# A fused MLP with its second layer token-major and LayerNorm per partition, and wave sums made in row groups

### Which function is being tuned?

```python
def _L1_conv_ref(x, w1, w2, ff_w0, ff_b0, ff_w1, ff_b1, ln_g, ln_b):
    ...
    def _layer_norm(h, g, b):                      # over the 128 channels of a token
        mu = jnp.mean(h, axis=-1, keepdims=True)
        var = jnp.mean(jnp.square(h - mu), axis=-1, keepdims=True)
        return (h - mu) * jax.lax.rsqrt(var + LN_EPS) * g + b
    ...
    h = _forward_fourier(x, w1, w2)                # xx + xy: inverse real FFTs of 16 mixed modes along rows and columns
    h1 = jax.nn.relu(jnp.einsum('bmni,ih->bmnh', h, ff_w0) + ff_b0)     # 128 -> 512
    h2 = jnp.einsum('bmnh,ho->bmno', h1, ff_w1) + ff_b1                 # 512 -> 128
    return _layer_norm(h2, ln_g, ln_b)
...
x = x + _L1_conv_ref(_gn(x), ...)                  # the next layer starts with group statistics of this x
```

### Which lines change?

The second layer's matmuls take 128 tokens of `h1` as weights and `w1c` as the moving operand, so that tokens lie on partitions; LayerNorm's variance then comes from `bn_stats` and `bn_aggr` on DVE for each partition, and the variance matmul, the square and the two full-width Ln and Exp are gone (Ln and Exp now work on 4 numbers per partition). The residual input is no longer transposed; GpSimd adds `ln_b` to it and adds the normalised result, and that sum is transposed on PE and copied out by ACT. The tiles are software-pipelined over five steps, all loops are unrolled, and stores are issued from SP. The wave stage multiplies each 32-mode block by itself, 128 result columns at a time, on its own 32 partitions (`PARTS` is 32) and into its own PSUM bank, with all loads issued at once; `waves` is now stored column by column. In the diff, removed lines of `mlp` (shown above) are left out.

```diff
--- before.py
+++ after.py
@@ -736,61 +736,57 @@
 def waves_along_rows(nc, number, mixed, inverse4, waves):
-    quads, ahead = COLS // 4, 8
+    groups, slots, ahead = 4, 4, 8
+    steps = COLS // (groups * slots)
     with ExitStack() as ctx:
         m = Scope(nc, ctx, f"wr{number}")
-        inv = m.sb("inv", [128, 4, 128])
-        fs = m.sb("fs", [128, 2, ahead, CH])
-        p_w = [m.ps(f"p_w{b}", [128, 4, 128]) for b in range(8)]
+        inv = m.sb("inv", [128, groups, 128])
+        fs = m.sb("fs", [128, steps, slots, CH])
+        p_w = [m.ps(f"p_w{b}", [128, slots, 128]) for b in range(2 * groups)]
         inv_loaded = m.sem("inv_loaded")
-        loaded = [m.sem(f"loaded{p}") for p in range(2)]
+        loaded = [m.sem(f"loaded{t}") for t in range(steps // 2)]
         made, even_read, odd_read = m.sem("made"), m.sem("even_read"), m.sem("odd_read")
         block = ctx.enter_context(nc.Block())
-        chunks = quads // ahead
-        view = mixed.rearrange("n k c -> (n k) c").rearrange("(t q p) c -> t p q c", q=ahead, p=128)
+        view = mixed.rearrange("n k c -> (n k) c").rearrange("(t s p) c -> t p s c", s=2 * slots, p=128)
         @block.sync
         def _(sp):
             sp.dma_start(inv[:, :, :], inverse4).then_inc(inv_loaded, 16)
-            def load(t, p):
-                if not early(t):
-                    sp.wait_ge(made, (t - 1) * ahead)
-                sp.dma_start(fs[:, p], pick(view, t)).then_inc(loaded[p], 16)
-            in_pairs(sp, chunks, load)
+            for t in range(steps // 2):
+                sp.dma_start(fs[:, 2 * t:2 * t + 2].rearrange("p a s c -> p (a s) c"), view[t]).then_inc(loaded[t], 16)
         @block.tensor
         def _(pe):
             pe.wait_ge(inv_loaded, 16)
-            def chunk(t, p):
-                pe.wait_ge(loaded[p], uses(t, p) * 16)
-                for q in range(ahead):
-                    if not (isinstance(t, int) and t == 0):
-                        pe.wait_ge((even_read, odd_read)[q % 2], (t - 1) * (ahead // 2) + q // 2 + 1)
-                    pe.matmul(p_w[q][:, :, :].rearrange("p a b -> p (a b)"), fs[:, p, q, :],
-                              inv[:, :, :].rearrange("p a b -> p (a b)"), start=True, stop=True).then_inc(made, 1)
-            in_pairs(pe, chunks, chunk)
-        def reader(eng, odd, copy, is_read):
-            def chunk(t, p):
-                for q in range(odd, ahead, 2):
-                    eng.wait_ge(made, t * ahead + q + 1)
-                    copy(waves[:, :, bass.ds((t * ahead + q) * 4, 4)].rearrange("c r n -> c n r"),
-                         p_w[q][:, :, :]).then_inc(is_read, 1)
-            in_pairs(eng, chunks, chunk)
+            for t in range(steps):
+                pe.wait_ge(loaded[t // 2], 16)
+                if t >= 2:
+                    pe.wait_ge(even_read, 2 * (t - 1))
+                    pe.wait_ge(odd_read, 2 * (t - 1))
+                for s in range(slots):
+                    for g in range(groups):
+                        part = slice(g * PARTS, (g + 1) * PARTS)
+                        mm = pe.matmul(p_w[t % 2 * groups + g][:, s, :], fs[part, t, s, :], inv[part, g, :],
+                                       start=True, stop=True)
+                        if s == slots - 1:
+                            mm.then_inc(made, 1)
+        def columns(t, g):
+            return waves[:, t * slots * groups:(t + 1) * slots * groups].rearrange("c (s g) r -> c g s r", g=groups)[:, g]
         @block.vector
         def _(dve):
-            reader(dve, 0, dve.tensor_copy, even_read)
+            for t in range(steps):
+                for g in range(0, groups, 2):
+                    dve.wait_ge(made, t * groups + g + 1)
+                    dve.tensor_copy(columns(t, g), p_w[t % 2 * groups + g][:, :, :]).then_inc(even_read, 1)
         @block.scalar
         def _(act):
-            reader(act, 1, lambda out, in_: act.activation(out, in_, ACT.Copy), odd_read)
+            for t in range(steps):
+                for g in range(1, groups, 2):
+                    act.wait_ge(made, t * groups + g + 1)
+                    act.activation(columns(t, g), p_w[t % 2 * groups + g][:, :, :], ACT.Copy).then_inc(odd_read, 1)
 def mlp(nc, half, x1, mixed_y, inverse_y, waves, prepared, ident, x2, stats):
@@ -798,210 +794,238 @@
...
+    w0, w1c, b0, vec_rows, eps = prepared
+    b1_row, g_row, b_row = (vec_rows[:, i, :] for i in range(3))
     tiles = ROWS // 2 // HALVES
     first_tile = half * tiles
...
+    blocks, groups = HIDDEN // 128, BANK // 128
     x1v = x1[half * 128:(half + 1) * 128].rearrange("(t r) (h p) c -> t p (r h) c", r=2, p=128)
     quadv = mixed_y[half * 128:(half + 1) * 128].rearrange("n k c -> (n k) c").rearrange("(t p) c -> t p c", p=128)
     with ExitStack() as ctx:
         m = Scope(nc, ctx, f"ml{half}")
         inv = m.sb("inv", [128, 2, BANK])
         fs = m.sb("fs", [128, 2, CH])
...
+        xs = m.sb("xs", [128, 4, groups, CH])
+        xb = m.sb("xb", [128, 2, groups, CH])
+        h = m.sb("h", [128, 2, BANK])
         h1 = m.sb("h1", [128, blocks, BANK])
...
+        y = m.sb("y", [128, 2, groups, CH])
+        y_stats = m.sb("y_stats", [128, groups, 6])
+        moments = m.sb("moments", [128, 2, groups, 2])
+        rstd = m.sb("rstd", [128, 2, groups])
+        z = m.sb("z", [128, 2, groups, CH])
+        x2t = m.sb("x2t", [128, 2, groups, CH])
+        x2s = m.sb("x2s", [128, 3, BANK])
         p_h = m.ps("p_h", [128, BANK])
         p_1 = [m.ps(f"p_1{b}", [128, BANK]) for b in range(blocks)]
...
+        p_2 = m.ps("p_2", [128, groups, CH])
+        p_x = m.ps("p_x", [128, groups, 128])
         inv_loaded = m.sem("inv_loaded")
...
+        x_loaded = [m.sem(f"x_loaded{p}") for p in range(4)]
         f_loaded = [m.sem(f"f_loaded{p}") for p in range(2)]
...
+        stored = [m.sem(f"stored{p}") for p in range(3)]
+        inverted, summed, first_made, rest_made = (m.sem(s) for s in ("inverted", "summed", "first_made", "rest_made"))
+        relu_act, relu_dve, second, biased = (m.sem(s) for s in ("relu_act", "relu_dve", "second", "biased"))
+        bn_step, spread, logged, rooted = (m.sem(s) for s in ("bn_step", "spread", "logged", "rooted"))
+        normal, x_biased, added = m.sem("normal"), m.sem("x_biased"), m.sem("added")
+        x_turned, copied, counted = m.sem("x_turned"), m.sem("copied"), m.sem("counted")
         block = ctx.enter_context(nc.Block())
...
+        def exists(t):
+            return 0 <= t < tiles
         @block.sync
         def _(sp):
+            def load(t):
+                if t >= 4:
+                    sp.wait_ge(x_biased, t - 3)
+                sp.dma_start(xs[:, t % 4], x1v[t]).then_inc(x_loaded[t % 4], 16)
+            def load_quad(q):
+                if q >= 2:
+                    sp.wait_ge(inverted, 2 * q - 2)
+                sp.dma_start(fs[:, q % 2, :], quadv[q]).then_inc(f_loaded[q % 2], 16)
+            load_quad(0)
             sp.dma_start(inv[:, :, :], inverse_y).then_inc(inv_loaded, 16)
...
+            load_quad(1)
+            for t in range(3):
+                load(t)
+            for n in range(tiles + 3):
+                if exists(n + 3):
+                    load(n + 3)
+                if n % 2 == 0 and exists(n + 4):
+                    load_quad(n // 2 + 2)
+                if exists(n - 3):
+                    t = n - 3
+                    sp.wait_ge(copied, t + 1)
+                    sp.dma_start(x2[:, (t + first_tile) * BANK:(t + first_tile + 1) * BANK],
+                                 x2s[:, t % 3, :]).then_inc(stored[t % 3], 16)
+            for p in range(3):
+                sp.wait_ge(stored[p], 16 * ((tiles - p + 2) // 3))
         @block.tensor
         def _(pe):
             def invert(t):
...
+                pe.wait_ge(f_loaded[t // 2 % 2], (t // 4 + 1) * 16)
+                pe.wait_ge(summed, t)
+                pe.matmul(p_h[:, :], fs[:, t // 2 % 2, :], inv[:, t % 2, :], start=True, stop=True).then_inc(inverted, 1)
+            def hidden(t, b):
+                pe.wait_ge(summed, t + 1)
+                if b == 0:
+                    pe.wait_ge(relu_dve, t)
+                elif t >= 1:
+                    pe.wait_ge(relu_act, (t - 1) * (blocks - 1) + b)
+                mm = pe.matmul(p_1[b][:, :], w0[:, b * 128:(b + 1) * 128], h[:, t % 2, :], start=True, stop=True)
+                mm.then_inc(first_made if b == 0 else rest_made, 1)
+            def project(t):
+                pe.wait_ge(relu_dve, t + 1)
+                pe.wait_ge(relu_act, (t + 1) * (blocks - 1))
+                pe.wait_ge(biased, t)
+                for j in range(groups):
+                    for b in range(blocks):
+                        mm = pe.matmul(p_2[:, j, :], h1[:, b, j * 128:(j + 1) * 128], w1c[:, b, :],
+                                       start=b == 0, stop=b == blocks - 1)
+                mm.then_inc(second, 1)
+            def turn(t):
+                pe.wait_ge(added, t + 1)
```

(197 more changed lines are left out.)

54 lines of the change are left out of this document (2 added, 52 removed).

### Where does the old version spend its time?

One profiled execution on the slowest core, in us unless ns is written; L12 is line 12 of the kernel. 1 busy time (PEld: TensorE's weight loads), 2 busy tenths in 40 slices (PEclk: granted clock), 3 DMA queues, 4 the chain that ended last, 5 costly groups with the idle time before them and its releaser, 6 DMA issues. The chain is left out here.

```text
span 5689.9 us, 105079 instructions
## 1 busy us (share of the span) xinstructions
PE 4931.8 (87%) x33952; PEld 3267.2 (57%) x33952; DVE 3320.7 (58%) x8740; ACT 3161.6 (56%) x6559; POOL 1805.2 (32%) x1388
## 2 busy tenths in 40 slices
PE   6999999999999986579998999987466676999982
PEld 5777777777777762434443444431123365989882
DVE  7878878778778873233333433330788821555564
ACT  1888888888888840234444444433355521555552
POOL 1666666666666620200000000000455500222221
PEclk8999999999999997889999999999799858999995
DMA  6222222222222259421111211126598819999982
GB/s 270 71 70 72 71 69 72 71 69 72 72 69 72 72 162 384 152 67 62 59 59 56 63 61 59 59 78 232 176 274 270 252 34 365 324 331 339 335 270 61
DMA packets 836440, 821.37 MB, mean 144 GB/s; under 512 B 65609, under 2 KB 705666, under 8 KB 827138
## 3 DMA queue, kind: packets, MB, share of 16 engines
q1 hardware_dynamic: 815954, 762.90, 43.4%
q0 software_dynamic: 13312, 41.96, 1.8%
q10 hardware_dynamic: 6720, 10.76, 0.5%
HBM read 607.69 MB, written 207.68 MB: 143 GB/s over the span
## 5 line engine op out<-in xcount | busy, mean ns | idle before, releaser
L299 POOL TENSOR_TENSOR at_bias<-at_tri,at_mask 128x1024 f32<-128x1024 f32 x512 | 1204.8, 2375 | 749.8 <-DVE at_neg_max L460 739.2
L409 ACT ACTIVATE at_probs<-at_neg_s,at_neg_max 128x256 f32<-128x256 f32 x2048 | 895.3, 503 | 0.1
L460 DVE CUSTOM_DVE_ANT_0 at_neg_s<-at_p_s,at_bias 128x256 f32<-128x256 f32 x2048 | 744.1, 420 | 47.3 <-PE at_p_s L333 47.3
L344 PE MATMUL at_p_t<-all_ident,at_probs 128*128 128x128 f32 x4096 | 628.2, 276 | 0.3 <-ACT at_probs_t L401 0.2
L1706 PE MATMUL dw_p_conv<-dw_xw,dw_wts 128*128 128x128 f32 x4096 | 507.7, 276 | 109.0 <-DMA dw_wts<-patch_w 59.7
L344 PEld LDWEIGHTS at_p_t<-all_ident,at_probs 128*128 128x128 f32 x4096 | 484.0, 141 | 136.6 <-issue 84.6
L1706 PEld LDWEIGHTS dw_p_conv<-dw_xw,dw_wts 128*128 128x128 f32 x4096 | 478.6, 190 | 127.6 <-issue 126.9
L899 PE MATMUL ml_p<-ml_h,l_w 128*128 128x512 f32 x1024 | 484.4, 596 | 1.6 <-DVE ml_h L966 1.6
L868 POOL DMA_DIRECT2D x<-ml_x2s x128 | 69.1, 539 | 1302.3 <-DVE ml_x2s L981 1302.3
L468 DVE COPY at_probs_t<-at_p_t 128x512 f32<-128x512 f32 x512 | 352.5, 689 | 203.5 <-PE at_p_t L344 203.5
L915 PE MATMUL ml_p<-ml_h,l_w1s 128*128 128x512 f32 x1024 | 469.2, 601 | 1.3 <-DVE ml_normed L974 1.3
(11 more groups left out here) (211 smaller groups left out, 9641.0 us busy)
## 6 DMA issues: line engine op xcount, KB each, us to landing
dw_wts<-patch_w SPq DMA_DIRECT2D x256, 512.0 KB, 8.1
dw_xw<-planes SPq DMA_DIRECT2D x128, 528.0 KB, 6.2
sp_xs<-x SPq DMA_DIRECT2D x128, 512.0 KB, 9.8
planes<-pw_plane SPq DMA_DIRECT2D x128, 264.0 KB, 4.6
in_xs<-in_x_dram SPq DMA_DIRECT2D x32, 1024.0 KB, 7.7
at_xs<-in_x_dram SPq DMA_DIRECT2D x256, 128.0 KB, 2.4
at_kvs<-in_L_conv_kv_x_dram SPq DMA_DIRECT2D x256, 128.0 KB, 2.5
at_mask<-in_L_conv_mask_bias_dram SPq DMA_DIRECT2D x256, 128.0 KB, 3.3
```

The costliest lines, as they stand in the source:

```text
L299: pool.tensor_tensor(bias[:, n % 2, part], tri[:, part], mask[:, n % 4].unsqueeze(1).broadcast_to((128, 4, COLS)), ALU.add).then_inc(maske ...
L344: mm = pe.transpose(p_t[h % 2][:, kh, qh * 128:(qh + 1) * 128], probs[:, h, qh, kh * 128:(kh + 1) * 128], ident[:, :])
L409: e = act.activation(probs[:, h, qh, :], neg_s[:, n % 2, h, qh, :], ACT.Exp, bias=neg_max[:, n % 2, i:i + 1], scale=-1.0)
L460: t = dve.tensor_tensor_reduce(neg_s[:, n % 2, h, qh, :], p_s[h][:, qh, :], bias[:, n % 2, i, :], -1.0, 3.0e38, ALU.add, ALU.min, neg_max[ ...
```

### What were the times without the change?

| | before |
|---|---|
| time, median of 3 runs (lowest to highest) | 5703.55 us (5700.68 to 5707.51) |
| the profiled execution: time / span | 5691.55 / 5689.9 us |
| busy share of the span: PE, PEld, DVE, ACT, POOL | 87%, 57%, 58%, 56%, 32% |
| stretch 2540 to 3130 us (tiles of the first half): PE busy | 572.89 of 590 us |
| stretch 3200 to 3780 us (tiles of the second half): PE busy | 580.00 of 580 us |
| the same stretch: DVE, ACT, POOL busy | 217.86, 269.71, 32.93 us |
| the same stretch: PE instructions, granted TensorE clock | 1493, 1.00 |

### Faster or slower?

Faster: a run takes 3.7% less time than it did.

The changed kernel takes 5492.69 us (median of 4 runs, 5482.33 to 5499.24) against 5702.11 us, a ratio of 0.963 with a 95% interval of 0.9613 to 0.9647. The profiled execution of the changed kernel, the slowest of its four, took 5499.24 us, and that of the kernel before 5691.55 us, faster than all of its other runs; the two traces so lie 192 us apart and not 209.

A forecast was written before the change was run, and what follows sets the result against it. The prediction took PE to bound both MLP and wave stage. It summed 65 us from MLP tiles and 52 from the wave stage, less 10 for the pipeline ends, to 107 us gained: 5597 us, range 5565 to 5640.

The forecast's parts named there:

- PE bounds both parts before: MLP tiles and wave stage: PE busy throughout, DVE and ACT less than half in the MLP; wave stage 115.2 against 66 us.
- the direction: Whole kernel: faster by over 0.2%, chance 0.92; within 0.2%, chance 0.02.
- DVE, ACT and POOL fit under PE: MLP tile: new work of about 6, 3.5 and 3 us fits under PE's 8.68, perhaps 8.8 us.
- The forecast's way to end slower: MLP: serial chain through second layer, DVE, ACT, DVE, POOL sets a 10.2 us tile; 5770 us; chance of slower 0.06.
- The price of the split second layer: MLP tile: 32 instructions at 0.124 us, 3.97 us in place of 3.44, so 0.53 us more.
- The removed variance: MLP tile: dropping two variance instructions and PE's wait for the square saves 1.12 us.
- The tile rounded up: MLP: 9.27 - 1.12 + 0.53 = 8.68, perhaps 8.8 us a tile; 128 tiles give back 60 to 75 us.
- The wave stage: Wave stage: 1024 row-group instructions at 0.05 to 0.07 us, copies 44 us on DVE; gives back 45 to 60 us.
- The three terms in the prediction's sum: Whole kernel: 65 us from MLP tiles, 52 from the wave stage, minus 10 for the ends of the halves.
- The end of each half: End of each MLP half: the longer pipeline costs some 5 us.
- The sum: Whole kernel: 65 + 52 - 10 = 107 us gained, so 5597 us.

### Why was the prediction wrong?

**The main cause of the measured outcome.** In the MLP, PE sets the pace, and a tile lasts about as long as the instructions written for PE. The change shortened a tile from 9.32 to 8.30 us, 131 us over 128 tiles. 0.86 us of that is the two 512-column instructions of the variance matmul: put back as a matmul that nothing waits for, they made the tile 9.16 us and the kernel 5602.1 us against 5492.7. The rest shows in a tile of the kernel before, here one of 9.26 us, from its second layer to that of the next (start us, us, engine, line, operation, count):

```profile
2652.05 3.65 PE L915 MATMUL ml_p<-ml_h,l_w1s 128*128 128x512 f32 x8
2655.54 1.02 PE L899 MATMUL ml_p<-ml_h,l_w 128*128 128x512 f32 x2
2656.48 1.13 PE L888 MATMUL ml_p_var<-ml_sq,l_mean_of 128*128 128x512 f32 x2
2657.44 2.74 PE L899 MATMUL ml_p<-ml_h,l_w 128*128 128x512 f32 x6
2660.02 1.02 PE L882 MATMUL ml_p_h<-ml_inv,ml_fs 128*128 128x512 f32 x2
2660.88 0.60 PE L907 MATMUL ml_p_x<-all_ident,ml_xs 128*128 128x128 f32 x4
2661.31 3.66 PE L915 MATMUL ml_p<-ml_h,l_w1s 128*128 128x512 f32 x8
```

Without waits eight such instructions hold PE for 3.44 us, so the twenty of a tile and the four transposes fill 20 x 0.43 + 0.43 = 9.03 us. The tiles have a mean of 9.32 us over the four of a loop turn, so 0.29 us of it were waits, though the view of the second half calls PE busy for 580.00 of 580 us. PE's wait for the square gave 0.2 us (that wait alone taken out of the old kernel: tile 9.12 us, 5670.9 against 5694.4) and the loops 0.06 (written out in the old kernel: 9.27 us). The split second layer costs 0.14 us (as 512 columns again, for the time alone: 8.17 us, 5477.0). 0.86 + 0.2 + 0.06 - 0.14 = 0.98 of the 1.02 us. The remainder is at the old second layer, whose eight instructions held PE for 2655.54 - 2652.05 = 3.49 us in place of 3.44, also with the square's wait gone and also with the loops written out. Its first matmul starts 0.05 to 0.10 us after DVE has read the PSUM bank that it overwrites; that it waits for this is likely, but no run took that wait out. So the deeper pipeline had at most 0.3 us a tile to hide in the old stream. Whether the new tile could keep its 8.30 us without it, no run tried. The two wave stages give another 70 us, from 63 and 64 to 29 us each; moved alone into the old kernel the new stage shrank both by the same amount.

**That PE bounds both parts before, and the direction: right.** PE was busy in the whole of the stretch from 3200 to 3780 us, and in the changed kernel a matmul put in and a second layer made shorter each moved the tile by their own length, 0.86 and 0.14 us.

**That DVE, ACT and POOL fit under PE: right.** They were forecast at about 6, 3.5 and 3 us of a tile and measured 5.3, 3.2 and 2.5. The forecast's way to end slower, a serial chain through second layer, DVE, ACT, DVE and POOL of 10.2 us, didn't set the time, since each tile's chain is spread over later tiles.

**The price of the split second layer: wrong, and the largest miss.** The prediction took 507.7 / 4096 = 0.124 us for a 128-column instruction from the depthwise stage and 0.43 us for a 512-column one from the difference of two lines, so the split seemed to cost 0.53 us a tile. The first is busy time divided by count, the second a distance between starts. A group's busy time holds the last instruction's tail (recorded length 0.27 us, start to start 0.11), which overlaps with what comes next; in groups of 16 that adds about 0.01 us to each. From start to start most instructions of the depthwise stage lie 0.111 to 0.112 us apart too. Measured start to start after the change, 32 instructions take 3.57 us, 0.112 each, and the split costs 0.14 us. The difference of 0.39 us over 128 tiles is 50 us. It alone moves the forecast from 5597 to 5547 us, below the range's lower end of 5565.

**The removed variance: nearly right, from the same kind of number.** Its price of 143.9 / 128 = 1.12 us a tile is busy time divided by count as well, and holds the tail. Measured, the two instructions and the wait for the square gave 0.86 + 0.2 = 1.06 us, so this term was 8 us too large, while the 0.05 us of wait at the old second layer, 6 us in all, was put at nothing.

**The tile rounded up: wrong by choice.** The terms gave 8.68 us; "perhaps 8.8" and a middle of 65 us threw away another 10 us. The tile before was taken from two neighbours at 9.27 us where the mean over the four of a loop turn is 9.32, which is 7 us more.

**The wave stage: right in mechanism, too dear in price.** The forecast saw from the attention's scores that row groups overlap (0.072 us for 256 columns), but put half as many columns at 0.05 to 0.07 us where 40.1 / 1024 = 0.039 us was measured. So it forecast 45 to 60 us back and 70 came. The three terms in the prediction's sum can be checked one by one: 1024 instructions took 40.1 us of PE, not 51 to 72; 64 copies took 39.9 us of DVE, near the forecast 44; and it is the copies that PE now waits for, some 0.2 of each 2.55 us. With the old strided layout and row groups kept, the stage took 43.4 us in place of 28.7 and PE waited 1.08 us of each 2.25. So of the 35 us a half, the row groups gave about 20 and the layout, added to them, about 15. Issuing all loads at once was not tried apart, but in the first wave stage of the kernel before PE ran its 128 instructions in 57.32 us without a gap, so it had no load to wait for once begun. The Trainium skill, page "TensorE: Matmul & The Clock Gate", section "Measured speedup vs the span model", lists four row tiles of 32 rows and 512 columns at 3.07 times the speed. Here, with 128 columns in fp32, 64 instructions, two steps of 32, were recorded in 2.37 us, 0.037 each with the start and tail of the steps counted in; 0.112 / 0.037 = 3.0 is near the page's figure. But inside a step 16 instructions start in 0.45 us, one each 0.028 us, and 0.112 / 0.028 = 4.0 is above it.

**The end of each half: wrong in sign.** The longer pipeline was charged 5 us a half. What the MLP stretches hold beside their 64 tiles went from 618.5 - 64 x 9.325 = 21.7 (tile times to three places, from means over 20 and more tiles) to 550.9 - 64 x 8.303 = 19.5 us in the first half and from 30.9 to 28.8 in the second. The longer pipeline does cost something: PE waits 4.75 us for POOL at its end, and from the start of the last second layer to the issue of the last store it is 3024.41 - 3013.63 = 10.8 us where it was 3117.92 - 3108.72 = 9.2. But the next stage's loads follow the last store sooner, as the timelines of the end of the first half show, the changed kernel first:

```profile
3022.63 1.12 PE L897 MATMUL ml_p_x<-all_ident,ml_x2t 128*128 128x128 f32 x4 [4.75 <-POOL ml_x2t L1022]
...
3024.41 0.33 SPq L862 DMA_DIRECT2D x<-ml_x2s  x1
...
3027.40 0.34 SPq L754 DMA_DIRECT2D wr_inv<-in_inverse_rows_dram  x1
```

And the kernel before:

```profile
3117.92 0.54 POOL L868 DMA_DIRECT2D x<-ml_x2s  x1 [7.29 <-DVE ml_x2s L981]
3126.47 0.35 SPq L754 DMA_DIRECT2D wr_inv<-in_inverse_rows_dram  x1
```

From the last store's issue to the next stage's first load it was 8.55 us with the store issued by POOL and is 2.99 us with the store issued by SP. No run moved the store alone, so that the issuing queue is the reason is argued, not shown.

**The sum.** 131 (forecast 65) + 70 (forecast 52) + 4 (forecast -10) = 205 us, the 204.7 of the changed stretches. All three terms fell short of what came, so the misses added up; only the variance's price erred the other way.

### What carries over to other kernels?

Where PE is busy throughout a stage, price a change by the distance from one instruction's start to the next, for both sides of the comparison, and never set a busy time divided by a count against such a distance. A busy share of 100% can still hold waits, here 0.29 of 9.32 us a tile; the starts show them. A matmul that exists only to sum or spread over partitions costs its full length there, here 0.86 us, while turning the operands, so that the sum runs along the free axis, cost 0.14 us. After row groups have made the matmuls cheap, look at the copies out of PSUM next: their layout gave about 15 of the 35 us of each wave stage.

### What did the runs show of the hardware?

- 32 fp32 matmul instructions of 128 columns, each with weights of its own, take 0.112 us each start to start, against 0.43 / 4 = 0.107 us for the same columns in instructions of 512. The 0.19 us weight loads are almost wholly hidden in both.
- Four row groups of 32 partitions passed 128-column instructions at 0.028 us each inside a step of 32, four in the 0.112 us that a full one takes; with the start and tail of each step it was 0.037 us, 3.0 times as fast as full ones.
- With PE waiting for copies half of the time (busy 7.04 of 13 us), the granted clock fell to 0.51, its lower level, for nearly 7 us; a step then took 2.32 us in place of 2.25.
- A copy of 128x512 fp32 out of PSUM took DVE 0.68 us into rows of 128 contiguous numbers and 1.03 to 1.13 us where neighbours lie 1 KB apart; a DVE add that read SBUF with a stride of 512 bytes took 1.05 us and without it 0.69.
- In the kernel before, the variance matmul's wait cost PE time on both sides of it: a tile whose hidden layer began at 2655.54 us shows 0.94 us from the instructions before it to it and 0.96 us from it to the next, where 0.86 is the length without a wait; both excesses went when the wait did. The same tile stands as fully busy in the profile.
